# Four-token window attention: a new order of the work on VectorE, ScalarE and TensorE

### Which function is being tuned?

```python
def _L0_attn_b_ref(x, w_qkv, w_out, b_out):        # x: layer-normed, (32, 256, 128)
    qkv = x @ w_qkv
    starts = jnp.arange(0, L - 4 + 1, 2)           # 127 windows of 4 tokens
    idx = starts[:, None] + jnp.arange(4)[None, :]
    q, k, v = jnp.split(qkv[:, idx], 3, axis=-1)   # each to (B, N, 4, 8, 16)
    dots = jnp.einsum('bnqhd,bnkhd->bnhqk', q, k) * C ** -0.5
    attn = jax.nn.softmax(dots, axis=-1)
    o = jnp.einsum('bnhqk,bnkhd->bnqhd', attn, v).reshape(B, N, 4, C)
    y = o @ w_out + b_out
    return jnp.zeros((B, L, C)).at[:, idx.reshape(-1), :].add(y.reshape(B, N * 4, C))
x = x + _L0_attn_b_ref(_layernorm(x), w_qkv, w_out, b_out)
```

### What was edited?

LEAD = 6 sets the products six samples ahead of the weighing and the projections eight; the ring of v grows from 8 to 12 samples. The softmax is split into `shift` (maximum, subtraction) and `normalise` (sum, reciprocal, weights). VectorE does the three weighings of a pair next to each other, with `shift` behind the first and `normalise` behind the third in every second pair, and puts both products behind them, with the residual between. TensorE's `front` becomes `turn_x` (transposes) and `project_in` (projections), with other work between; both `sum_heads`, and the second `project_in`, now stand behind the three spreads. ScalarE's order is made to match.

```diff
+    LEAD, V_RING = 6, 12
-        v = sb("v", [P, 8, 2, P + 2])
+        v = sb("v", [P, V_RING, 2, P + 2])
-            def softmax(k):
+            def shift(k):                          # VectorE
                 reach(dve, dots_ps, 4 * k + 4)
                 ... maximum, subtraction
+            def normalise(k):
                 reach(dve, expd, k + 1)
                 ... sum, reciprocal, mask, weights
-            for s in range(4):
-                products(s)
-            softmax(0)
+            for s in range(LEAD):
+                products(s)
+                if s == 3:
+                    shift(0)
+            normalise(0)
             for r in range(PAIRS):
-                ahead = r + 2 < PAIRS
-                if ahead:
-                    products(2 * r + 4)
-                weigh(r, OWN)
-                weigh(r, NEXT)
-                if ahead:
-                    products(2 * r + 5)
-                weigh(r, PREV)
-                if r % 2 == 1 and ahead:
-                    softmax(r // 2 + 1)
+                k, ahead = r // 2 + 1, 2 * r + LEAD < B
+                weigh(r, OWN)
+                if r % 2 == 1 and k < BATCHES:
+                    shift(k)
+                weigh(r, NEXT)
+                weigh(r, PREV)
+                if r % 2 == 1 and k < BATCHES:
+                    normalise(k)
+                if ahead:
+                    products(2 * r + LEAD)
                 if r:
                     add(r - 1)
+                if ahead:
+                    products(2 * r + LEAD + 1)
...
-            def front(s):                          # TensorE
+            def turn_x(s):
                 reach(pe, normed, s + 1)
                 reach(pe, qkv_sb, s)
                 ... two transposes
+            def project_in(s):
                 reach(pe, xT_sb, s + 1)
                 ... three matmuls
-            for s in range(4):
-                front(s)
-                if s:
-                    sum_heads(s - 1)
-            front(4)
-            sum_heads(3)
-            front(5)
+            for s in range(LEAD + 2):
+                turn_x(s)
+                if s > 1:
+                    sum_heads(s - 2)
+                project_in(s)
             for r in range(PAIRS):
-                ahead = r + 2 < PAIRS
+                ahead, new = 2 * r + LEAD, 2 * r + LEAD + 2
                 spread_weights(r, OWN)
                 spread_weights(r, NEXT)
-                if r % 2 == 0 and r:
+                if new < B:
+                    turn_x(new)
+                spread_weights(r, PREV)
+                if new < B:
+                    project_in(new)
+                if r:
                     project(r - 1)
-                if r + 3 < PAIRS:
-                    front(2 * r + 6)
-                if ahead:
-                    sum_heads(2 * r + 4)
-                spread_weights(r, PREV)
-                if r + 3 < PAIRS:
-                    front(2 * r + 7)
-                if ahead:
-                    sum_heads(2 * r + 5)
-                if r % 2 == 1:
-                    project(r - 1)
+                if ahead < B:
+                    sum_heads(ahead)
+                if new < B:
+                    turn_x(new + 1)
+                if ahead < B:
+                    sum_heads(ahead + 1)
+                if new < B:
+                    project_in(new + 1)
             project(PAIRS - 1)
```

More of the change, by code:

```diff
@@ L858, in products @@
                 last.then_inc(multiplied, 1)
-            def softmax(k):
-                scores = dots.rearrange("p (j n) -> p j n", j=4)
-                over = lambda t: t[:, None, :].broadcast_to([P, 4, P])
+            scores = dots.rearrange("p (j n) -> p j n", j=4)
+            over = lambda t: t[:, None, :].broadcast_to([P, 4, P])
+            def shift(k):
                 reach(dve, dots_ps, 4 * k + 4)
@@ L884, in weigh @@
                                              spread[u % 2][a].rearrange("p (c n) -> p c n", c=4),
-                                             v[:, 2 * (r % 4):2 * (r % 4) + 2, :, at:at + P]
+                                             v[:, 2 * r % V_RING:2 * r % V_RING + 2, :, at:at + P]
                                              .rearrange("p s b n -> p (s b) n"), ALU.mult)
@@ L930, in copy_qkv @@
                                qk_bank.rearrange("p (c n) -> p c n", c=4), ACT.Copy)
-                reach(act, weighed, 3 * (s // 2 - 3))
-                act.activation(v[:, s % 8, :, 1:P + 1], v_bank.rearrange("p (b n) -> p b n", b=2),
+                reach(act, weighed, 3 * (s // 2 - V_RING // 2 + 1))
+                act.activation(v[:, s % V_RING, :, 1:P + 1], v_bank.rearrange("p (b n) -> p b n", b=2),
                                ACT.Copy).then_inc(qkv_sb, 1)
@@ L942, in _ @@
             act.wait_ge(zeroed, 1)
-            for s in range(B):
+            for s in range(LEAD + 2):
                 copy_x(s)
-                if s + 2 < B:
-                    norm(s + 2)
+                norm(s + 2)
                 copy_qkv(s)
-                if s % 4 == 1 and s > 4:
-                    exps(s // 4 - 1)
-            exps(BATCHES - 1)
+                if s == LEAD - 1:
+                    exps(0)
+            for r in range(PAIRS):
+                new = range(2 * r + LEAD + 2, min(2 * r + LEAD + 4, B))
+                softmax = r % 2 == 1 and r // 2 + 1 < BATCHES
+                if softmax and not new:
+                    exps(r // 2 + 1)
+                for s in new:
+                    copy_x(s)
+                    if softmax and s == new[0]:
+                        exps(r // 2 + 1)
+                    if s + 2 < B:
+                        norm(s + 2)
+                    copy_qkv(s)
         @block.tensor
@@ L1009, in project @@
                 last.then_inc(y_ps, 1)
-            for s in range(4):
-                front(s)
-                if s:
-                    sum_heads(s - 1)
-            front(4)
-            sum_heads(3)
-            front(5)
+            for s in range(LEAD + 2):
+                turn_x(s)
+                if s > 1:
+                    sum_heads(s - 2)
+                project_in(s)
             for r in range(PAIRS):
-                ahead = r + 2 < PAIRS
+                ahead, new = 2 * r + LEAD, 2 * r + LEAD + 2
                 spread_weights(r, OWN)
                 spread_weights(r, NEXT)
-                if r % 2 == 0 and r:
-                    project(r - 1)
-                if r + 3 < PAIRS:
-                    front(2 * r + 6)
-                if ahead:
-                    sum_heads(2 * r + 4)
-                spread_weights(r, PREV)
-                if r + 3 < PAIRS:
-                    front(2 * r + 7)
-                if ahead:
-                    sum_heads(2 * r + 5)
-                if r % 2 == 1:
-                    project(r - 1)
+                if new < B:
[4 more added lines that the diff above has]
+                if r:
+                    project(r - 1)
+                if ahead < B:
[6 more added lines that the diff above has]
+                    project_in(new + 1)
             project(PAIRS - 1)
```

### What did one profiled run look like?

One profiled execution on the slowest core, in us unless ns is written; L12 is line 12 of the kernel. 1 busy time (PEld: TensorE's weight loads), 2 busy tenths in 40 slices (PEclk: granted clock), 3 DMA queues, 4 the chain that ended last, 5 costly groups with the idle time before them and its releaser, 6 DMA issues. The chain is left out here.

```text
span 2435.7 us, 41878 instructions
## 1 busy us (share of the span) xinstructions
PE 1849.5 (76%) x13041; PEld 1248.9 (51%) x13041; DVE 1667.4 (68%) x3810; ACT 1227.2 (50%) x3051; POOL 328.6 (13%) x359
## 2 busy tenths in 40 slices
PE   2399995666658886666654987898968888888796
PEld 1144443545545655445542653476746666666474
DVE  3555554899957886899974334325768888888765
ACT  0388885555443321455430012214857777777575
POOL 0000000000012322000000014210023333333300
PEclk9999998888868998788876999857989999999898
DMA  4000000000000000000013029500000000000002
GB/s 165 7 2 2 2 2 1 0 0 0 0 1 1 1 1 1 1 0 0 0 33 105 0 71 305 176 0 0 0 1 1 0 0 0 0 0 1 1 0 69
DMA packets 53081, 57.75 MB, mean 24 GB/s; under 512 B 1280, under 2 KB 50688, under 8 KB 52736
## 3 DMA queue, kind: packets, MB, share of 16 engines
q1 hardware_dynamic: 50880, 52.36, 6.8%
q10 hardware_dynamic: 2112, 4.19, 0.5%
HBM read 47.77 MB, written 8.78 MB: 23 GB/s over the span
## 5 line engine op out<-in xcount | busy, mean ns | idle before, releaser
L422 ACT ACTIVATE spike_w<-banks 128x1024 f32<-128x1024 f32 x256 | 244.7, 1025 | 44.4 <-PE banks L457 43.3
L1860 ACT ACTIVATE gqa_pr<-banks,gqa_nmx 128x128 f32<-128x128 f32 (+1 forms) x512 | 207.8, 429 | 5.4 <-DVE gqa_nmx L1762 4.6
L744 PE MATMUL banks<-weights,fp_xq 128*128 128x128 f32 x128 | 35.7, 434 | 191.9 <-DVE fp_xq L550 191.9
L151 DVE BATCH_NORM_STATS2 st<-x (+1 forms) x640 | 140.3, 281 | 35.8 <-DMA x<-scratch 16.5
L1774 DVE COPY gqa_pT<-banks 128x384 f32<-128x384 f32 x256 | 130.6, 551 | 24.1 <-PE banks L1948 23.4
L1761 DVE TENSOR_REDUCE gqa_mx<-banks 128x2 f32<-128x512 f32 (+1 forms) x192 | 131.9, 687 | 16.2 <-PE banks L1938 14.4
L471 PE MATMUL banks<-spike_w,spike_vp 128*32 128x256 f32 x2048 | 137.9, 387 | 3.1 <-ACT spike_w L422 1.4
L1936 PE MATMUL banks<-gqa_kh,gqa_qh 128*128 128x512 f32 x192 | 93.1, 485 | 52.1 <-DVE gqa_kl L1754 32.8
L1271 PE MATMUL banks<-taps_w,hyena_xnT 128*128 128x384 f32 x384 | 131.4, 493 | 0.0
L752 PE MATMUL banks<-wguT,fp_xqT 128*128 128x352 f32 x256 | 125.3, 578 | 7.3 <-DVEq L645 3.8
L744 PEld LDWEIGHTS banks<-weights,fp_xq 128*128 128x128 f32 x128 | 22.9, 217 | 198.8 <-DVE fp_xq L550 198.8
(11 more groups left out here) (258 smaller groups left out, 4759.8 us busy)
## 6 DMA issues: line engine op xcount, KB each, us to landing
hyena_toep<-filters SPq DMA_DIRECT2D x64, 512.0 KB, 5.4
raw_weights<-in_wr SPq DMA_DIRECT2D x1, 4596.0 KB, 13.7
x<-in_x SPq DMA_DIRECT2D x4, 1024.0 KB, 15.5
scratch<-x SPq DMA_DIRECT2D x4, 1024.0 KB, 9.7
out<-x SPq DMA_DIRECT2D x1, 4096.0 KB, 15.9
weights<-in_wf SPq DMA_DIRECT2D x1, 1095.5 KB, 15.9
filters<-filter_h SPq DMA_DIRECT2D x1, 384.0 KB, 2.5
x<-scratch ACTq DMA_DIRECT2D x4, 0.5 KB, 10.8
```

The source lines that it names most:

```text
L151: dve.bn_stats(self.st[:, k * 2 + u, half, :], self.x[:, k * 2 + u, half, :])
L422: act.activation(w[:, u % RING, 2 * half:2 * half + 2, :, :].rearrange("p g m n -> p (g m n)"), banks_of(u, half).rearrange("p a n -> p (a ...
L1860: last = act.activation(pr[:, r, j, P * half:P + 2 * P * half], bank[:, j - heads.start, :], ACT.Exp, bias=nmx[:, r, half, j:j + 1], scale ...
```

### What were the times without the change?

| What | us |
|---|---|
| time of the kernel, median of 3 | 2436.12 |
| the profiled execution | 2438.03 |
| its span in the trace | 2435.7 |
| first xn (L143) to the first attn (L875) of the window stage | 711.5 to 739.5 |
| products of one sample (L856), two instructions of mean 1222 ns | 2.44 |
| weighing of one step (L883), two of mean 683 ns | 1.37 |
| maximum and subtraction (L864, L866), means 692 and 691 ns | 1.38 |
| sum, reciprocal, edge mask, weights (L868, L870, L872, L875), 823.50 to 826.37 | 2.87 |
| residual and statistics of a pair (L892, four of L151), 837.18 to 838.68 | 1.50 |
| output projection of a pair on TensorE (L1003, L1007), 828.43 to 831.34 | 2.91 |
| halves of one step on GpSimd (L842), mean 1493 ns | 1.49 |

### Faster or slower?

Change in run time: +1.2%.

The changed kernel takes 2467.02 us (median of four runs, 2460.8 to 2471.11) against 2435.99 us: 31 us more. The ratio is 1.0122, with a 95% interval of 1.0107 to 1.0138. It is slower, as forecast, by nearly twice the 17 us of the forecast.

The account below looks back on a forecast made before the run. VectorE and TensorE were taken as nearly full, with a new loop in every pair: 228 us against 215 from the first weights on, 13 + 4 = 17 us slower, so 2453 us, 8 times in 10 between 2434 and 2476.

Parts of the forecast that it names:

- A loop of 3.76 us in every pair: Window stage, pair's end: VectorE idles 3.76 us while TensorE sums (1.07), projects (1.56) and spreads the next weights (1.13).
- A pair of 14.25 us without softmax, one of 17.0 with it, 31.3 a batch: Window stage: time between successive pairs' first weighings, 14.25 us without softmax, 17.0 with; 31.3 us a batch against 27.
- the 27 that the forecast set against it: Window stage of the kernel before: a batch of about 27 us, with VectorE and TensorE both nearly full.
- Two more samples in the lead-in, about 4 us: Lead-in of the window stage: two more samples there add about 4 us.
- Waits that the change removes: Window stage: maximum's wait on last sum, projections' on ScalarE's copy (0.47 us each), much product overlap with GpSimd (1.81 against 3.01).

### Why was the prediction right in its direction and short in its size?

**The main cause of the slowdown is a loop between the two engines that the new order closes once per pair.** VectorE ends a pair with products; TensorE, in its fixed order, must wait for them, sum them, project a sample and spread the next weights, and only then can VectorE weigh again. VectorE's waits for the spread grew from 15.3 to 68.6 us. With the spreads of the next pair ahead of the last sum and projection, and all else of the change kept, the kernel took 2428.8 us instead of 2467.0, 0.9972 of the kernel before: this order on TensorE cost all that the change lost.

The forecast was 2453 us, 17 us more than before; measured were 31 us more, 2467.0. Its steps, one by one:

- *A loop of 3.76 us in every pair, in which VectorE stands while TensorE sums, projects and spreads, priced from rows at full clock:* right where the clock was full. There the wait was 3.73 us (1.07 for the sum, 1.56 for the projection, 1.13 for the spread, by the rows of before).
- *A pair of 14.25 us without softmax, one of 17.0 with it, 31.3 a batch:* right for full clock. With matmuls added that keep TensorE from idling, the pairs took 14.07 and 16.58 us, 30.65 a batch. In the kernel as changed a pair without softmax took 14.0 to 15.7 us and one with it 18.1 to 19.4, 33.3 a batch on average. A batch of the kernel before takes 27.8 us, not the 27 that the forecast set against it; its sum doesn't use that number.
- *Two more samples in the lead-in, about 4 us:* right, 3.8 us.
- *Waits that the change removes:* right. The maximum's wait on the last sum went from 13.7 us to none in the loop. The projections' wait for ScalarE's copy fell from 15.2 to 1.0 us. The products fell from a mean of 1222 to 1067 ns: one sample still takes 2.89 us while GpSimd adds halves, and 1.8 us when it doesn't. The Trainium skill, page "SBUF — State Buffer", section "Who interferes with whom", names the port pair that VectorE and GpSimd share as the one place where the two hold each other up. These rows agree, as far as they go: they show the longer products beside GpSimd's work, and not the port.
- *The step that failed* is the term for TensorE's part of the loop, 3.76 us in every pair: it was taken at full clock, the clock in the rows of the kernel before, and the prediction did not ask what the new waits of TensorE would do to that clock. In the softmax pairs TensorE idles some 2.7 us behind the output projection of a pair and works little in the microseconds after; the granted clock was then 0.62 from 833 to 842 us, for instance, the last sum took 1.94 instead of 1.07 us, and VectorE's wait became 5.25 to 6.56 us in these pairs, and 5.37 in two of the others. Keeping TensorE busy in those waits, with nothing else changed, brought 14.7 us back (2452.3 us). That is about the 14 us by which 2453 fell short of 2467.

The Trainium skill, page "TensorE: Matmul & The Clock Gate", section "HAM oscillation — how this bites in real kernels", describes a kernel whose TensorE is slowed over and over by waits between its bursts. The trace agrees: in each of the six full batches the granted clock fell behind the softmax and came back (full from 810 to 833, 0.62 to 842, full again), and it was 1.00 throughout 794 to 848 in the run with added matmuls.

So the 38 us between the changed kernel and the one with early spreads divide into about 15 us of clock and 23 us of the loop at full clock (2452.3 - 2428.8 = 23.5). They are not independent: with the spreads early the clock was 1.00 from 783 to 920 by itself, and TensorE's waits for products were 1.6 us at most there. With the last sum alone moved behind the spreads the kernel took 2440.2 us. In the batches where the clock stayed full this order was as fast as the one with both steps moved (27.1 and 27.3 us); in three later ones the clock fell behind the softmax, which cost 8.5 of the 11.4 us to 2428.8. With the projection alone moved it took 2466.5 us: no gain, since the lower clock stayed and a new wait of 1.1 to 3.0 us came ahead of the third weighing of nearly every pair.

### What carries over to other kernels?

When two engines with fixed orders feed each other, look at the last instruction of a round on one and at the first of the next, and add up what the other engine must do between them: a lead of more samples hides nothing if the next round's input is queued behind a step that waits for this round's output. Queue what the other engine needs next ahead of the step that must wait. And price TensorE's steps at the clock that its new idle times will leave it, not at the clock of the profile before.

### What did the runs show of the hardware that was not expected?

In the changed kernel TensorE's waits for products in the loop were 2.71 us at most, and still the granted clock fell in each of the six full batches, down to 0.50: sums took 1.94 instead of 1.07 us, a projection up to 2.93 instead of 1.56. Such a wait alone doesn't settle it: with only the last sum moved, two waits of 2.7 us (ahead of 770.90 and 798.03) left the clock at 1.00 and the next, ahead of 825.16, did not. What decides between them no run here shows. Matmuls whose output nobody reads, put into these waits, made the kernel 14.7 us faster, though each takes half a microsecond of TensorE.
